# A metaformer kernel: a block's rows are turned ahead of the convolution, and the convolution runs two pairs behind

## The chip, the cores and the metric

The kernel runs on one core of a Trainium2 chip. Its metric is the device time of one execution in microseconds, and less is better. The core has TensorE (PE in the profile, its weight loads PEld), VectorE (DVE), ScalarE (ACT), GpSimd (POOL) and SyncE (SP), each with a queue of its own that it works off in order. They wait for one another by semaphores only.

## The reference, cut to what matters

```python
# x: (4, 256, 64, 64), all float32
x = x + deform_conv(layernorm_over_channels(x))
t = tokens(x)                       # 16384 tokens of 256 channels
t = t + moe(layernorm(t))           # moe has its own residual: out = tokens + ...
...
def deform_conv(x):
    pout = conv3x3(x, p_weight) + p_bias        # 27 channels: 18 offsets, 9 masks
    py, px = base + offsets                     # one point for each of 9 taps
    sampled = bilinear(x, py, px) * sigmoid(mask)
    return einsum('bckhw,ock->bohw', sampled, weight) + bias
def moe(tokens):                                # 8 experts, top 2
    for e in range(8):
        h = gelu(tokens @ w1[e] + b1[e]); y = h @ w2[e] + b2[e]
        out = out + combine[:, e:e+1] * y
```

## The kernel before, in words

**Groups and iterations.** The 16384 tokens are 32 groups of 512 tokens (4 tiles of 128). The kernel is a software pipeline: in iteration i several stages run on different groups. A (group i) loads, normalizes and turns the channels, P (i - 2) computes the offsets, B (i - 8) samples and convolves, M (i - 9) normalizes and routes, R (i - 10) gives each token its place among the experts' rows, O and W collect and store finished groups (the list `JOINS` says in which iteration). Iterations 8 to 39 have stage B. Those from 40 on have none and are the tail.

**Steps.** An iteration has 18 steps j, one for each pair of samples (4 tiles times 9 taps are 36 samples of 128 tokens). Step j of stage B is this, on each engine:

- GpSimd gathers sample n into a ring of 8 patches (L581), 128 rows of 4 KB, when sample n - 8 is blended.
- ScalarE in `keep_pair(j)` copies the turned pair from PSUM to `sampT` (L678). The ring `sampT` has two places (`TRING = 2`), so the copy waits until the convolution of pair j - 2 is done. Then it scales the first corner of both samples of pair j + 3 (`first_corner`, L671).
- VectorE blends the other three corners of pair j (L886, six instructions). After them come the things that hang on certain steps: `finish_tile`, `channel_stats`, `norm_tiles`, `mix_tile`, `sum_block`.
- TensorE in `transpose_pair(j)` turns the pair (L1168, four transposes) and then in `convolve_pair(j - 1)` convolves the pair before it (L1192, eight matmuls).

**Blocks.** The experts' work is 326 blocks of 128 rows, each for one expert. They belong to ten chunks of 2 to 4 groups. `plan()` gives the step at which each block begins (`BEGINS`): in stage B's time two steps out of three begin one (steps with step % 3 of 0 or 1), in the tail every step. For a block that begins in step s, SyncE fetches its rows at s - 2 (L469) and TensorE turns them (`take_block`, L1203, two transposes). ScalarE copies them to `zinT` (L701), after its `keep_pair` and `first_corner` of the same step, and copies the next block's first weights (L696). TensorE multiplies (`hidden_block`, L1212, eight matmuls), and ScalarE applies gelu (L708). At s + 1 TensorE multiplies by the second weights into the single bank `ps_y` (`result_block`, L1234, four matmuls). At s + 4 VectorE adds the rows (`sum_block`, L920) and at s + 5 SyncE stores them (L475). `result_block` waits for the `sum_block` of the block before, as both use `ps_y`. The number of a block's expert is read into registers for four blocks at a time (`expert_of`), on TensorE in the first `result_block` that needs it.

TensorE's order within a step is thus: turn the pair, convolve, take a block, result of the block before, hidden, and then the work of the other stages at their steps. ScalarE's order is: keep the pair, first corners, take a block, next weights, gelu, the others.

**GpSimd's other work.** Between the gathers of one iteration stand eight scatters of rows to the experts (`spread`, L534, samples 13 to 20), four that fill ends where a chunk is over (L541, samples 21 to 24), and eight gathers of finished rows (`collect`, L555, every second sample from 21 on). VectorE uses the collected rows in `mix_tile` at steps 10, 12, 14 and 16.

Of the kernel before, what the change touches and what calls it, by code (L numbers as in the profile page):

```python
# [58 lines left out]
ZRING, WRING, HRING, YRING = 5, 2, 2, 3  # L59
LOADS = 4  # L60


# [18 lines left out]
def plan():  # L81


    begins, joins, step = [], [], -1
    last_b = FIRST[-1] + LAG_B
    for c, n in enumerate(CHUNKS):
        ready = (FIRST[c] + n - 1 + LAG_R) * PAIRS + 12
        for _ in range(BLOCKS[c]):
            step = max(step + 1, ready)
            while step // PAIRS < last_b and step % 3 == 2:  # L90
                step += 1
            begins.append(step)
        done = (step + PAIRS - 1) // PAIRS
        for _ in range(n):
            joins.append(max(done, joins[-1] + 1 if joins else 0))
    return begins, joins


BEGINS, JOINS = plan()
FETCH, RESULT, SUMMED, STORED = -2, 1, 4, 5  # L100


def build(nc, groups, xg, conv_w, conv_b, off_w, off_b, router_w, w1, b1, w2, b2,
# [8 lines left out]
    with ctx:  # L112
# [236 lines left out]

        last = max(JOINS[-1] + 1, (BEGINS[-1] + STORED) // PAIRS) + 1  # L350

# [19 lines left out]
        def block_at(i, j, phase):  # L371

            return begins_at.get(i * PAIRS + j - phase)

# [12 lines left out]
        def block_bank(b):  # L387

            return ps_t[1] if b % 2 and BEGINS[b] >= (groups + LAG_B) * PAIRS else ps_f

# [17 lines left out]
        def _(sp):  # L408
# [49 lines left out]
            def body(i, on):  # L458
# [18 lines left out]
                for j in range(PAIRS):  # L477
                    if j == 0 and on["A"]:
                        bring_in(a)
                    if (b := block_at(i, j, STORED)) is not None:  # L480
                        store_block(b)
                    if (b := block_at(i, j, FETCH)) is not None:
                        fetch_block(b)
                    if j == 10 and on["A"]:
                        keep_table(a)
                    if j == 16 and on["X"]:
                        sp.wait_ge(s_xb_used, x)
                        sp.dma_start(xb[:], xg[x]).then_inc(s_xb, 16)
                    if j == 7 and on["W"]:
                        o = JOINS.index(i - 1)  # L490
                        sp.wait_ge(s_o, CC * o + CC)
                        sp.dma_start(out[o], outT[:]).then_inc(s_out, 16)
# [11 lines left out]
        def _(pool):  # L504
# [14 lines left out]
            def body(i, on):  # L519
# [58 lines left out]
                for s in range(SAMP):  # L578
                    n = SAMP * g + s
                    pool.wait_ge(s_samp, count(n - GRING + 1))  # L580
                    nc.gpsimd.indirect_dma_start(  # L581
                        patch[:, n % GRING], None, table,
                        bass.IndirectOffsetOnAxis(idx_ring[:, g % RING, s:s + 1], 0)).then_inc(s_patch[n % GRING], 16)
                    if 13 <= s < 13 + SLOTS and on["R"]:
                        spread(s - 13)
                    if s == 17 and on["M"]:
                        rsqrt_tiles()
                    if s == 19 and on["A"]:
                        rsqrt_channels(a)
                    if 21 <= s < 21 + ZROWS // ZDMAS and chunk_over:  # L590
                        fill_ends(s - 21)
                    if 21 <= s < 21 + 2 * SLOTS and s % 2 and on["O"]:
                        collect((s - 21) // 2)

# [5 lines left out]
        def _(act):  # L600
# [58 lines left out]
            def body(i, on):  # L659
# [20 lines left out]
                def expert_of(b):  # L680

                    if b not in experts:
                        c = chunk_of_block(b)
                        till = min(b + LOADS, BLOCK0[c + 1])
                        act.wait_ge(s_blk, c + 1)
                        _, got = nc.values_load_multi_w_load_instructions(
                            block_e[0:1, b:till], engines=[mybir.EngineType.Activation], min_val=0, max_val=E - 1)
                        experts.update(zip(range(b, till), got))
                    return experts[b]

                def first_weights(b):
# [3 lines left out]
                    act.wait_ge(s_h, count(b - WRING + 1))  # L695
                    nc.scalar.copy(w1e[:, b % WRING].unsqueeze(1), w1s[:, bass.ds(e, 1)]).then_inc(s_w1e, 1)  # L696

                def take_block(b):
# [16 lines left out]
                for j in range(PAIRS):  # L715
# [8 lines left out]
                    if j == 9 and on["P"]:  # L724
                        squash_mask(p)
                    if (b := block_at(i, j, 0)) is not None:
                        if b == 0:
                            first_weights(b)
                        take_block(b)
                        if b + 1 < NBLOCKS and chunk_of_block(b + 1) == chunk_of_block(b):  # L730
                            first_weights(b + 1)
                        hidden_block(b)
                    if (b := block_at(i, j, FETCH)) is not None and b and b in BLOCK0:
                        first_weights(b)
# [31 lines left out]
        def _(dve):  # L766
# [102 lines left out]
            def body(i, on):  # L869
# [178 lines left out]
                for j in range(PAIRS):  # L1048
# [16 lines left out]

                    if j == 3 and on["M"]:
                        finish_tile(TILES - 1, m)
                    if j == 4 and on["A"]:
# [3 lines left out]
                    if j == 8 and on["P"]:  # L1072
                        for _ in take_offsets(p):
                            pass
                    if on["B"] and j in (8, 12, 17):
                        finish_tile((8, 12, 17).index(j), g)
                    if j == 9 and on["A"]:
# [9 lines left out]
        def _(pe):  # L1087
# [66 lines left out]
            def body(i, on):  # L1154
# [16 lines left out]

                def convolve_pair(j):
                    pe.wait_ge(s_sampT, PAIRS * g + j + 1)
                    for h in range(2):
                        t, k = tile_of(2 * j + h)
                        dst = ps_conv[t % 2][:, 0:C]
                        if k == 0:

                            pe.wait_ge(s_x1, count(TILES * g + t - 1))
                            if g == 0:  # L1180

                                pe.wait_ge(s_a_raw, 2 * LAG_B)
                            if t == 0:
                                pe.wait_ge(s_xb, 16 * g + 16)
                            for cc in range(CC):
# [30 lines left out]
                def expert_of(b):  # L1216

                    if b not in experts:
# [3 lines left out]
                        _, got = nc.values_load_multi_w_load_instructions(  # L1222
                            block_e[0:1, b:till], engines=[mybir.EngineType.PE], min_val=0, max_val=E - 1)
                        experts.update(zip(range(b, till), got))
# [14 lines left out]
                for j in range(PAIRS):  # L1239
                    if on["B"]:  # L1240
                        transpose_pair(j)
                        if j:
                            convolve_pair(j - 1)
                    if (b := block_at(i, j, 0)) is not None:
                        take_block(b)
                    if (b := block_at(i, j, RESULT)) is not None:
                        result_block(b)
                    if (b := block_at(i, j, 0)) is not None:
                        hidden_block(b)
# [45 lines left out]
                    if j in (3, 5) and on["W"]:  # L1295
# [11 lines left out]
                        ins.then_inc(s_o_t, 1)  # L1307
                if on["B"]:
                    convolve_pair(PAIRS - 1)

            prologue(bring_in, back, offsets)
# [59 lines left out]
```

## Time and profile before

| | |
|---|---|
| median of 3 runs | 3098.19 us (3097.29 to 3101.39) |
| the profiled execution | 3098.65 us, span 3096.7 us |
| busy: PE, DVE, ACT, POOL | 84%, 69%, 49%, 63% of the span |
| moved by DMA | 868 MB, mean 280 GB/s |
| mean granted TensorE clock | 0.945 of full speed |

Stage B runs from 105 to 2833 us of the span. An iteration that begins 12 blocks takes 82 to 90 us, and there are 21 of these. The tail is what lies behind 2833 us. A matmul's end is modelled, so the distance from start to start is what a group of matmuls really takes. A number in square brackets behind a row of the timeline is the engine's idle time before it, and what ended it.

### The profile page before, as it was taken

The numbers are of one execution on the slowest core, as the hardware profiler recorded it, in microseconds if no ns is written. First come the engines' busy times: TensorE is split into PE (matmuls) and PEld (weight loads), VectorE is DVE, ScalarE is ACT, GpSimd is POOL, SyncE is SP. The second block draws the span as 40 slices with busy tenths as digits, with TensorE's granted clock in tenths as the row PEclk, the third lists the DMA queues.
The fourth block names the chain that finished last, engine by engine and source line by source line (L and its number), as shares of the span: only waits on it lengthen the run. The fifth ranks groups of instructions, "written<-read, shape, count | busy, mean of one in ns | idle before, by whom it ended". The sixth has DMA issues, their size and how long they took to land.

```text
span 3096.7 us, 54155 instructions
## 1 busy us (share of the span) xinstructions
PE 2602.5 (84%) x14164; PEld 2107.1 (68%) x14164; DVE 2144.1 (69%) x6795; ACT 1501.9 (49%) x3547; POOL 1940.9 (63%) x1842
## 2 busy tenths in 40 slices
PE   6687878987888979889799888999788888988776
PEld 3476657775777757777677767777677777776662
DVE  4787867677677777768677777778677777774322
ACT  3444435553555535555455535555355455554441
POOL 2577766567766576666766677666767676664314
PEclk9899889998999989999899989999899999999895
DMA  5998878888888878888888878898888898985433
GB/s 166 346 333 306 316 273 281 305 272 280 313 311 308 286 271 302 300 286 290 316 302 299 292 265 312 309 319 294 288 292 302 288 320 297 311 293 196 142 113 119
DMA packets 344289, 868.16 MB, mean 280 GB/s; under 512 B 45868, under 2 KB 162740, under 8 KB 343864
## 3 DMA queue, kind: packets, MB, share of 16 engines
q0 software_dynamic: 193664, 684.44, 63.2%
q1 hardware_dynamic: 150328, 180.28, 17.3%
q8 instruction: 123, 2.02, 0.3%
q14 instruction: 174, 1.43, 0.1%
HBM read 723.90 MB, written 140.65 MB: 279 GB/s over the span
## 4 chain that ended last, share of the span: by engine, by line
PE 58%; DVE 11%; POOL 9%; issue 9%; DMA 7%; ACT 4%; SPq 1%; ACTq 0%; POOLq 0%; DVEq 0%
PE ps_conv L1192 19%; PE ps_y L1234 10%; PE ps_f L1212 10%; DVE samp L886 6%; PE ps_t L1168 5%; DMA patch<-patch_table,idx_ring 5%; POOL patch L581 5%; PE ps_m L1125 4%; POOL z_rows L534 3%; PE ps_n L1304 2%; PE ps_f L1203 2%; ACT zinT L701 2%; PE ps_n L1267 1%; PE ps_n L1301 1%; ACT samp L671 1%
## 5 line engine op out<-in xcount | busy, mean ns | idle before, releaser
L886 DVE SCALAR_TENSOR_TENSOR samp<-patch,w_ring,samp 128x256 f32<-128x256 f32 x3456 | 1503.4, 478 | 432.3 <-ACT samp L671 428.7
L581 POOL DMA_INDIRECT patch<-patch_table,idx_ring x1152 | 1242.0, 1078 | 759.1 <-DVE samp L886 501.7
L1192 PE MATMUL ps_conv<-convw,sampT 128*128 128x256 f32 x4608 | 1156.6, 394 | 71.9 <-ACT sampT L678 71.5
L1192 PEld LDWEIGHTS ps_conv<-convw,sampT 128*128 128x128 f32 x4608 | 864.6, 199 | 180.8 <-ACT sampT L678 81.6
L671 ACT ACTIVATE samp<-patch,w_ring 128x256 f32<-128x256 f32 x1152 | 541.7, 512 | 347.8 <-DMA patch<-patch_table,idx_ring 344.2
L678 ACT COPY sampT<-ps_t 128x512 f32<-128x512 f32 x576 | 337.5, 586 | 336.7 <-PE ps_t L1168 335.0
L1234 PE MATMUL ps_y<-w2s,hT 128*128 x1304 | 357.9, 398 | 164.3 <-DVE yout L920 90.3
L1212 PE MATMUL ps_f<-zinT,w1e 128*128 128x128 f32 x2400 | 338.2, 285 | 104.7 <-ACT zinT L701 104.7
L1212 PEld LDWEIGHTS ps_f<-zinT,w1e 128*128 128x128 f32 x2400 | 309.1, 195 | 148.4 <-ACT zinT L701 140.3
L1168 PE MATMUL ps_t<-ident,samp 128*128 128x128 f32 x2304 | 365.3, 283 | 42.2 <-DVE samp L886 42.0
L1234 PEld LDWEIGHTS ps_y<-w2s,hT 128*128 128x128 f32 x1304 | 229.0, 192 | 239.0 <-issue 218.2
L534 POOL DMA_INDIRECT z_rows<-z,slot x256 | 302.8, 1183 | 114.4 <-issue 77.6
L555 POOL DMA_INDIRECT ygot<-y_rows,yslot x256 | 264.6, 1034 | 159.2 <-DVE acc L1045 78.8
L1168 PEld LDWEIGHTS ps_t<-ident,samp 128*128 128x128 f32 x2304 | 284.8, 147 | 116.2 <-DVE samp L886 53.2
L708 ACT ACTIVATE hT<-ps_f,b1s 128x128 f32<-128x128 f32 x600 | 187.7, 363 | 295.3 <-PE ps_f L1212 294.5
L696 ACT COPY w1e<-w1s 128x512 f32 x326 | 203.1, 623 | 115.8 <-PE ps_f L1212 72.6
L920 DVE SCALAR_TENSOR_TENSOR yout<-zin,ps_y 128x256 f32<-128x256 f32 x326 | 153.5, 471 | 124.4 <-PE ps_y L1234 119.1
L1125 PE MATMUL ps_m<-chan,offw 128*96 128x512 f32 x384 | 176.8, 599 | 0.0
L701 ACT COPY zinT<-ps_f 128x256 f32<-128x256 f32 x300 | 111.1, 370 | 118.9 <-PE ps_f L1203 118.6
L1042 DVE TENSOR_SCALAR acc<-ygot,share,mv_b 128x256 f32<-128x256 f32 x128 | 53.4, 417 | 112.2 <-DMA ygot<-y_rows,yslot 69.4
L1203 PE MATMUL ps_f<-ident,zin 128*128 128x128 f32 x600 | 115.4, 274 | 2.1 <-DMA zin<-z_rows 2.1
L1125 PEld LDWEIGHTS ps_m<-chan,offw 128*96 128x96 f32 x384 | 62.8, 167 | 75.7 <-issue 72.9
(158 smaller groups left out, 2032.3 us busy)
## 6 DMA issues: line engine op xcount, KB each, us to landing
zin<-z_rows SPq DMA_DIRECT2D x326, 136.0 KB
y_rows<-yout SPq DMA_DIRECT2D x326, 128.0 KB
patch_table<-xt SPq DMA_DIRECT2D x96, 256.0 KB
patch<-patch_table,idx_ring POOLq DMA_INDIRECT x1152, 6.2
xb<-xg SPq DMA_DIRECT2D x34, 512.0 KB, 6.8
out<-outT SPq DMA_DIRECT2D x32, 512.0 KB, 4.7
xa<-xg SPq DMA_DIRECT2D x26, 512.0 KB, 8.5
patch_table<-acc SPq DMA_DIRECT2D x16, 256.0 KB
```

Of the source, the lines that this page charges most:

```text
L534: nc.gpsimd.indirect_dma_start(z_rows, bass.IndirectOffsetOnAxis(slot[:, r, choice, t:t + 1], 0), z[:, r % 2, t], None).then_inc(s_scat[r ...
L555: nc.gpsimd.indirect_dma_start(ygot[:, choice, t], None, y_rows[c], bass.IndirectOffsetOnAxis(yslot[:, o, choice, t:t + 1], 0)).then_inc(s ...
L581: nc.gpsimd.indirect_dma_start(patch[:, n % GRING], None, table, bass.IndirectOffsetOnAxis(idx_ring[:, g % RING, s:s + 1], 0)).then_inc(s_ ...
L671: nc.scalar.activation(samp[:, n % SRING], patch[:, n % GRING, 0:C], ACT.Copy, scale=w_ring[:, gg % RING, 0, s:s + 1]).then_inc(s_first, 1)
L678: nc.scalar.copy(sampT[:, j % TRING], ps_t[j % 2][:]).then_inc(s_sampT, 1)
L696: nc.scalar.copy(w1e[:, b % WRING].unsqueeze(1), w1s[:, bass.ds(e, 1)]).then_inc(s_w1e, 1)
L886: ins = nc.vector.scalar_tensor_tensor(samp[:, n % SRING], src, w_ring[:, g % RING, c, s:s + 1], samp[:, n % SRING], ALU.mult, ALU.add)
L1125: ins = nc.tensor.matmul(ps_m[0:96], offw[:, cc, ky].rearrange("p x o -> p (x o)"), src, start=(n == 0), stop=(n == 5))
L1168: ins = nc.tensor.transpose(ps_t[j % 2][:, h, cc], samp[:, (2 * j + h) % SRING, cc * PT:(cc + 1) * PT], ident[:])
L1192: ins = nc.tensor.matmul(dst, sampT[:, j % TRING, h, cc], convw[:, k, cc], start=False, stop=(k == TAPS - 1 and cc == CC - 1), skip_group_ ...
L1212: ins = nc.tensor.matmul(block_bank(b)[:, 1, fc], w1e[:, b % WRING, cc, fc * PT:(fc + 1) * PT], zinT[:, b % WRING, cc], start=(cc == 0), s ...
L1234: ins = nc.tensor.matmul(ps_y[:], hT[:, b % HRING, fc], w2s[:, bass.ds(e, 1), fc].rearrange("p o c -> p (o c)"), start=(fc == 0), stop=(fc ...
```

## The change

On TensorE `take_block` moves ahead of the convolution, and in step j the convolution is now that of pair j - 2. The last two pairs of a group are convolved in steps 0 and 1 of the next iteration, and `finish_tile` follows them by moving to steps 9, 13, 0 and 4. The number of the expert is read behind the convolution. The compiler's run-time bound checks on the number are left out. `TRING` and ScalarE's `keep_pair` are as before.

`plan()` lets a chunk's blocks begin six steps later. In the tail a block begins only every third step, and its parts stand further apart, each with a lag for blocks in stage B's time and one for the tail. GpSimd's collects move to the front of the iteration, its scatters to the back half, and the fills among them. By the plan 55 blocks in place of 51 begin in the tail (271 in place of 275 before it). The last joins are in iterations 47, 49 and 50 where they were in 46, 47 and 48.

```diff
+COLLECT_AT = (1, 3, 5, 8, 10, 12, 14, 17)
+SPREAD_AT = (19, 21, 23, 26, 28, 30, 32, 35)
+FILL_AT = (20, 25, 29, 33)
...
-        ready = (FIRST[c] + n - 1 + LAG_R) * PAIRS + 12
+        ready = (FIRST[c] + n - 1 + LAG_R + 1) * PAIRS
...
-            while step // PAIRS < last_b and step % 3 == 2:
+            while step % 3 == 2 if step // PAIRS < last_b else step % 3:
                 step += 1
             begins.append(step)
-        done = (step + PAIRS - 1) // PAIRS
+        done = (step + (9 if step // PAIRS < last_b else 0) + PAIRS - 1) // PAIRS
...
-FETCH, RESULT, SUMMED, STORED = -2, 1, 4, 5
+FETCH, BEGUN, HIDDEN, RESULT, SUMMED, STORED = (-2, -5), (0, 0), (0, 4), (1, 8), (4, 9), (5, 10)
+OPENING, WEIGHTS_NEXT = (-2, -1), (0, 1)
+NUMBERED = (0, 6)
...
+def is_late(b):
+    return BEGINS[b] >= (FIRST[-1] + LAG_B) * PAIRS
...
+        def blocks_at(i, j, phase):
+            found = [begins_at.get(i * PAIRS + j - phase[late]) for late in range(2)]
+            return [b for late, b in enumerate(found) if b is not None and is_late(b) == late]
...
# GpSimd
-                    if 13 <= s < 13 + SLOTS and on["R"]:
-                        spread(s - 13)
-                    if s == 17 and on["M"]:
+                    if s in COLLECT_AT and on["O"]:
+                        collect(COLLECT_AT.index(s))
+                    if s == 18 and on["M"]:
                         rsqrt_tiles()
-                    if s == 19 and on["A"]:
+                    if s == 20 and on["A"]:
                         rsqrt_channels(a)
-                    if 21 <= s < 21 + ZROWS // ZDMAS and chunk_over:
-                        fill_ends(s - 21)
-                    if 21 <= s < 21 + 2 * SLOTS and s % 2 and on["O"]:
-                        collect((s - 21) // 2)
+                    if s in SPREAD_AT and on["R"]:
+                        spread(SPREAD_AT.index(s))
+                    if s in FILL_AT and chunk_over:
+                        fill_ends(FILL_AT.index(s))
...
# ScalarE: in stage B's time the order stays; in the tail the parts stand apart
+                def next_weights(b):
+                    if b + 1 < NBLOCKS and chunk_of_block(b + 1) == chunk_of_block(b):
+                        first_weights(b + 1)
...
-                    if (b := block_at(i, j, 0)) is not None:
+                    if (b := block_at(i, j, BEGUN)) is not None:
                         if b == 0:
                             first_weights(b)
                         take_block(b)
-                        if b + 1 < NBLOCKS and chunk_of_block(b + 1) == chunk_of_block(b):
-                            first_weights(b + 1)
+                        if not is_late(b):
+                            next_weights(b)
+                    if (b := block_at(i, j, HIDDEN)) is not None:
                         hidden_block(b)
...
# VectorE
-                    if j == 3 and on["M"]:
-                        finish_tile(TILES - 1, m)
+                    if j in (0, 4) and on["M"]:
+                        finish_tile(2 + j // 4, m)
...
-                    if on["B"] and j in (8, 12, 17):
-                        finish_tile((8, 12, 17).index(j), g)
+                    if j in (9, 13) and on["B"]:
+                        finish_tile((9, 13).index(j), g)
...
# TensorE
                     if on["B"]:
                         transpose_pair(j)
-                        if j:
-                            convolve_pair(j - 1)
-                    if (b := block_at(i, j, 0)) is not None:
+                    if (b := block_at(i, j, BEGUN)) is not None:
                         take_block(b)
+                    if j >= 2 and on["B"]:
+                        convolve_pair(g, j - 2)
+                    if j < 2 and on["M"]:
+                        convolve_pair(m, PAIRS - 2 + j)
+                    if (b := block_at(i, j, NUMBERED)) is not None:
+                        expert_of(b)
                     if (b := block_at(i, j, RESULT)) is not None:
                         result_block(b)
-                    if (b := block_at(i, j, 0)) is not None:
+                    if (b := block_at(i, j, HIDDEN)) is not None:
                         hidden_block(b)
...
-                if on["B"]:
-                    convolve_pair(PAIRS - 1)
```

## Rows read from the trace of the kernel before

**Rows 1.** Busy time by stretch: us, engines with (x instructions), clock, DMA share, GB/s

```profile
893.30:983.30 90.00, 80.75 (x470) 66.44 (x468) 65.80 (x208) 48.78 (x118) 58.70 (x57) 1.00 0.87 304
1611.70:1701.90 90.20, 80.73 (x470) 66.48 (x468) 65.75 (x207) 48.78 (x118) 58.54 (x57) 1.00 0.85 300
1432.80:1521.60 88.80, 70.35 (x343) 56.32 (x342) 67.02 (x225) 36.59 (x82) 66.43 (x61) 0.87 0.81 287
105.00:165.00 60.00, 47.85 (x231) 37.96 (x232) 52.15 (x150) 30.00 (x64) 41.76 (x37) 0.88 0.94 350
2833.00:3021.00 188.00, 145.84 (x858) 119.81 (x858) 50.16 (x150) 82.62 (x226) 51.42 (x54) 0.95 0.39 123
3021.00:3096.70 75.70, 48.66 (x114) 18.98 (x112) 20.76 (x49) 12.21 (x21) 38.03 (x40) 0.52 0.37 120
```

**Rows 2.** Waits of TensorE, 893.3 to 983.3 us: total us, times, longest

```profile
PE ps_f L1212 <- ACT zinT L701: 3.8, 6, 1.5
PE ps_y L1234 <- DVE yout L920: 2.7, 3, 1.4
PE ps_y L1234 <- issue: 2.7, 3, 1.0
```

**Rows 3.** Timeline of TensorE, 939.7 to 953 us: start, us, group, idle before

```profile
939.79 0.66 PE L1168 MATMUL ps_t<-ident,samp 128*128 128x128 f32 x4
940.28 1.89 PE L1192 MATMUL ps_conv<-convw,sampT 128*128 128x256 f32 x8
942.01 0.38 PE L1203 MATMUL ps_f<-ident,zin 128*128 128x128 f32 x2
942.86 1.16 PE L1212 MATMUL ps_f<-zinT,w1e 128*128 128x128 f32 x8 [0.46 <-ACT zinT L701]
943.85 0.60 PE L1168 MATMUL ps_t<-ident,samp 128*128 128x128 f32 x4
944.29 1.89 PE L1192 MATMUL ps_conv<-convw,sampT 128*128 128x256 f32 x8
946.02 0.38 PE L1203 MATMUL ps_f<-ident,zin 128*128 128x128 f32 x2
947.40 1.13 PE L1234 MATMUL ps_y<-w2s,hT 128*128 x4 [1.00 <-issue]
948.37 1.05 PE L1212 MATMUL ps_f<-zinT,w1e 128*128 128x128 f32 x8
949.26 0.60 PE L1168 MATMUL ps_t<-ident,samp 128*128 128x128 f32 x4
```

**Rows 4.** Timeline of ScalarE, 944 to 950 us

```profile
944.16 0.62 ACT L708 ACTIVATE hT<-ps_f,b1s 128x128 f32<-128x128 f32 x2 [0.83 <-PE ps_f L1212]
944.67 0.59 ACT L678 COPY sampT<-ps_t 128x512 f32<-128x512 f32 x1
945.13 0.93 ACT L671 ACTIVATE samp<-patch,w_ring 128x256 f32<-128x256 f32 x2
946.44 0.37 ACT L701 COPY zinT<-ps_f 128x256 f32<-128x256 f32 x1 [0.38 <-PE ps_f L1203]
```

**Rows 5.** Waits of the whole span, and the costliest groups of VectorE (mean ns)

```profile
PE ps_y L1234 <- issue: 47.1, 55, 2.3
...
L886 DVE SCALAR_TENSOR_TENSOR samp<-patch,w_ring,samp 128x256 f32<-128x256 f32 x3456 | 1503.4, 478 | 432.3 <-ACT samp L671 428.7 <-issue 1.1
L920 DVE SCALAR_TENSOR_TENSOR yout<-zin,ps_y 128x256 f32<-128x256 f32 x326 | 153.5, 471 | 124.4 <-PE ps_y L1234 119.1 <-DMA y_rows<-yout 5.2
L910 DVE TENSOR_SCALAR z<-x,mv_b,rs_b 128x256 f32<-128x256 f32 x128 | 45.5, 418 | 0.0
```

**Rows 6.** Wait of VectorE, 1432.8 to 1521.6 us, and the timeline of GpSimd there

```profile
DVE acc L1042 <- DMA ygot<-y_rows,yslot: 9.9, 3, 5.3
...
1458.34 5.66 POOL L534 DMA_INDIRECT z_rows<-z,slot  x1 [0.30 <-issue]
```

**Rows 7.** Timeline of TensorE in the tail, 2961 to 2964.9 us

```profile
2961.04 1.13 PE L1234 MATMUL ps_y<-w2s,hT 128*128 x4 [0.69 <-ACT hT L708]
2962.01 1.05 PE L1212 MATMUL ps_t<-zinT,w1e 128*128 128x128 f32 x8
2962.90 0.38 PE L1203 MATMUL ps_f<-ident,zin 128*128 128x128 f32 x2
...
2964.00 1.13 PE L1234 MATMUL ps_y<-w2s,hT 128*128 x4 [0.72 <-ACT hT L708]
```

**Rows 8.** Timeline of TensorE among the last joins, 3039 to 3050.6 us

```profile
3039.54 1.01 PE L1293 MATMUL ps_n<-ident,comb 128*8 128x128 f32 x4 [0.82 <-ACT outT L760]
...
3050.46 0.37 PE L1293 MATMUL ps_n<-ident,comb 128*8 128x128 f32 x1 [0.82 <-ACT outT L760]
```

**Rows 9.** Clock by stretch, and TensorE's timeline ahead of the second

```profile
2944.00:2948.00 4.00, 3.10 (x18) 2.47 (x17) 0.62 (x2) 0.62 (x2) 1.89 (x2) 1.00 0.44 136
2949.30:2952.70 3.40, 2.92 (x12) 2.44 (x12) 0.70 (x2) 1.66 (x5) 2.13 (x3) 0.51 0.36 111
...
2949.09 1.87 PE L1212 MATMUL ps_t<-zinT,w1e 128*128 128x128 f32 x8 [1.05 <-ACT zinT L701]
```

More of the change, by code:

```diff
@@ L60 @@
 LOADS = 4
+CLAMPED = "list_blocks counts experts from 0 and takes the minimum with E - 1"
+COLLECT_AT = (1, 3, 5, 8, 10, 12, 14, 17)
+SPREAD_AT = (19, 21, 23, 26, 28, 30, 32, 35)
+FILL_AT = (20, 25, 29, 33)
 def constant_columns():
@@ L348, in build @@
         N_PAD = 4 * TABLES
-        last = max(JOINS[-1] + 1, (BEGINS[-1] + STORED) // PAIRS) + 1
+        last = max(JOINS[-1] + 1, (BEGINS[-1] + STORED[1]) // PAIRS) + 1
         def active(i):
@@ L371, in block_at @@
         def block_at(i, j, phase):
-            return begins_at.get(i * PAIRS + j - phase)
+            return next(iter(blocks_at(i, j, phase)), None)
+        def blocks_at(i, j, phase):
+            found = [begins_at.get(i * PAIRS + j - phase[late]) for late in range(2)]
+            return [b for late, b in enumerate(found) if b is not None and is_late(b) == late]
         def chunk_of_block(b):
@@ L387, in block_bank @@
         def block_bank(b):
-            return ps_t[1] if b % 2 and BEGINS[b] >= (groups + LAG_B) * PAIRS else ps_f
+            return ps_t[1] if b % 2 and is_late(b) else ps_f
         def before_in_bank(b):
@@ L481, in body @@
                         store_block(b)
-                    if (b := block_at(i, j, FETCH)) is not None:
+                    for b in blocks_at(i, j, FETCH):
                         fetch_block(b)
@@ L686, in expert_of @@
                         _, got = nc.values_load_multi_w_load_instructions(
-                            block_e[0:1, b:till], engines=[mybir.EngineType.Activation], min_val=0, max_val=E - 1)
+                            block_e[0:1, b:till], engines=[mybir.EngineType.Activation], min_val=0, max_val=E - 1,
+                            skip_runtime_bounds_check_because=CLAMPED)
                         experts.update(zip(range(b, till), got))
@@ L729, in body @@
                         take_block(b)
-                        if b + 1 < NBLOCKS and chunk_of_block(b + 1) == chunk_of_block(b):
-                            first_weights(b + 1)
+                        if not is_late(b):
+                            next_weights(b)
+                    if (b := block_at(i, j, HIDDEN)) is not None:
                         hidden_block(b)
-                    if (b := block_at(i, j, FETCH)) is not None and b and b in BLOCK0:
+                    if (b := block_at(i, j, WEIGHTS_NEXT)) is not None and is_late(b):
+                        next_weights(b)
+                    if (b := block_at(i, j, OPENING)) is not None and b and b in BLOCK0:
                         first_weights(b)
@@ L1170, in transpose_pair, with convolve_pair @@
                     ins.then_inc(s_trans, 1)
-                def convolve_pair(j):
-                    pe.wait_ge(s_sampT, PAIRS * g + j + 1)
+                def convolve_pair(gg, j):
+                    pe.wait_ge(s_sampT, PAIRS * gg + j + 1)
                     for h in range(2):
@@ L1177, in convolve_pair @@
                         if k == 0:
-                            pe.wait_ge(s_x1, count(TILES * g + t - 1))
-                            if g == 0:
+                            pe.wait_ge(s_x1, count(TILES * gg + t - 1))
+                            if gg == 0:
                                 pe.wait_ge(s_a_raw, 2 * LAG_B)
                             if t == 0:
-                                pe.wait_ge(s_xb, 16 * g + 16)
+                                pe.wait_ge(s_xb, 16 * gg + 16)
                             for cc in range(CC):
@@ L1222, in expert_of @@
                         _, got = nc.values_load_multi_w_load_instructions(
-                            block_e[0:1, b:till], engines=[mybir.EngineType.PE], min_val=0, max_val=E - 1)
+                            block_e[0:1, b:till], engines=[mybir.EngineType.PE], min_val=0, max_val=E - 1,
+                            skip_runtime_bounds_check_because=CLAMPED)
                         experts.update(zip(range(b, till), got))
```

## The prediction, made before the changed kernel was run

> **What bounds the kernel now.** I read the busy time by stretch first, since averages over the whole span mix stages. An iteration with 12 blocks has TensorE busy for 80.75 of 90.00 us at full clock [rows 1]; the second such row, 700 us later, is the same to 0.02 us, and the plan has 21 of these iterations. VectorE has 66 us of work there, ScalarE 49, GpSimd 59. TensorE's waits come next [rows 2]: 9.2 us of idle in all, 3.8 for ScalarE's copy `zinT`, 2.7 for VectorE's `sum_block`, 2.7 for "issue", the reading of experts' numbers. The timeline shows TensorE's groups packed start to start [rows 3]. So TensorE's queue sets the pace, and a microsecond put into it costs a microsecond.
>
> The DMA engines are busy for 0.87 of that iteration at 304 GB/s, but for 0.94 at 350 GB/s in an early one of 60 us [rows 1]; they are near a bound, not at it. An iteration between chunks (3 blocks, 88.80 us) is another case: TensorE 70, but GpSimd 66.43 us in 61 instructions, and each DMA issue has a pause of 0.30 us ahead of it [rows 1, 6], together some 84 of 88.80. GpSimd bounds these; there are 8. The tail is 188 us with blocks and 75.7 us with joins alone, at clock 0.52 [rows 1].
>
> **A block's step in stage B.** From start to start [rows 3]: turning a pair 0.44 (943.85 to 944.29), convolving 1.73 (944.29 to 946.02), with its last end 1.89 behind its start, hidden 0.89 (948.37 to 949.26), result 0.97 at most (947.40 to 948.37), 0.87 when nothing waits. Taking a block is two of the four equal transposes, 0.22. A step that takes a block with no result in it lasts 943.85 - 939.79 = 4.06, of which the wait for `zinT` is part. A step with a result too lasts 0.44 + 1.73 + 0.22 + 0.87 + 0.89 = 4.15. The shown one lasts 5.41, since it holds a reading of experts' numbers, whose price is 5.41 - 4.15 = 1.26.
>
> After the change the order is turn, take, convolve pair j - 2, result, hidden. The `zinT` copy could now run under the convolution. But ScalarE's queue has `keep_pair(j)` and two first corners ahead of that copy, and `keep_pair(j)` waits for pair j - 2, as `sampT` has two places. Before, pair j - 2 was convolved a step earlier; now it is convolved in this very step, behind `take_block`. What is queued behind the waiting instruction is just the copy that TensorE needs next. From ScalarE's rows [rows 4]: keep starts at 944.67, first corners at 945.13, and they leave the engine free 0.93 - 0.10 later, so `zinT`, 0.37 long, ends 0.46 + 0.83 + 0.37 = 1.66 behind keep's start. With 0.08 and 0.06 for the two semaphores, hidden starts 1.80 behind the convolution's end. The step is 0.44 + 0.22 + 1.89 + 1.80 + 0.89 = 5.24. The result fits into the stall. Cost: 1.18 for each step without, 1.09 for each with a result. At 6 + 6 in each of 21 iterations: 126 x 1.18 + 126 x 1.09 = **+286**. If ScalarE came to `keep_pair` late anyway, this would be less; but its gelu ends 944.78, 0.93 behind the step's start [rows 3, 4], where the convolution would end at 2.55. So both ends are near: 250 to 300.
>
> **Reading the experts' numbers** now stands behind the convolution and ahead of the stall. "issue" took 47.1 us in 55 waits [rows 5], nearly all in stage B: **-50**, between 0 (the reading delays hidden as well) and -70 (55 x 1.26).
>
> **The wait of `result_block` for `sum_block`.** With blocks in two steps running, the second's result in step J waits for VectorE's sum at the end of step J + 2, which needs the first corners that ScalarE scales in step J - 1. These now end 2.55 + 0.08 + 0.46 + 0.93 = 4.02 behind that step's start. Six blend instructions start 0.5 apart (0.478 each) and a sum takes 0.47 [rows 5], so the sum ends near 7.4 with nothing between, and the result is due at 5.24 + 0.44 + 1.73 = 7.41. Nothing is to spare, where before there was over 1 us. Anything VectorE does between blend and sum at steps 4, 7, 10, 13 and 16 now lands on TensorE: two finish_tiles, the statistics, norm_tiles (4 x 0.418), two mixes, 8 us in all by like instructions. Already 2.7 is waited [rows 2]. I take +5 an iteration, **+105**, between 0 (VectorE runs further ahead) and 9 (+190).
>
> **The gathers' stretches.** Collecting ahead of mixing removes VectorE's 9.9 us wait in an iteration between chunks, and spacing the scatters removes a scatter that held GpSimd for 5.66 us where the others take about 1 [rows 6]. GpSimd's count of DMAs stays, so its some 84 us of 88.80 leave about 5 each: 8 x 5 and a little in iterations 10 to 12, **-45** (0 to -90). Fetching, storing and the `xb` load keep their margins of two to five steps.
>
> **The tail.** A block costs 2964.00 - 2961.04 = 2.96 us, and 0.7 of it is the wait for gelu [rows 7]. Taking, hidden and result of three blocks in turn remove that wait: 0.22 + 0.89 + 0.87 = 1.98 at least. A fetch must now come back within two blocks' time of the sum that frees its place, and numbers are read every four blocks: I take 2.4. 55 x 2.4 = 132 in place of 51 x 2.96 = 151. Five more joins are worked in among them, at about 3.6 us of TensorE each, +18, so 188 becomes 187, and I leave it at 188 or 189. Behind the last block stand two joins where seven took 3050.46 - 3039.54 = 10.9 each [rows 8]: about 14 until the first collected rows are mixed, 2 x 10.9 and the output, 38 in place of 75.7. That is -37, and four blocks fewer in stage B are -9: **-46** (-20 to -70).
>
> **Sum.** 286 - 50 + 105 - 45 - 46 = +250 on the profiled 3098.65 us, 3349; the median of the runs is 0.5 us lower, which I ignore.
>
> **Rivals.**
>
> Forecast, 0.72: the copy behind the waiting `keep_pair` stalls each block's step. 3349, for itself 3230 to 3450.
>
> The stall also lowers TensorE's clock, 0.12. It idles 1.80 us in each step without a result. In the tail one wait of 1.05 us behind thin work was followed by 3.4 us at 0.51, 1.2 GHz, where a hidden group took 1.87 in place of 1.05, while the stretch before stood at 1.00 [rows 9]. Priced at 0.8 us twice a stalled step: 126 x 1.6 = +200, 3550. Against it: the rows of the packed iterations stand at 1.00 with waits of 0.5 to 1.0 us in them [rows 1 to 3].
> The Trainium skill warns of just this ("TensorE: Matmul & The Clock Gate", section "A second HAM failure mode: psum-queue depth-cycling"): small idles between groups of matmuls can let the clock swing between its two levels. By that rule it would come out at this rival's time, by the packed rows of this trace alone at the forecast's; the one fall shown agrees with the rule.
>
> ScalarE's wait is hidden, 0.08: this ends on the other side. If ScalarE reached `keep_pair(j)` only after the convolution's end, the copy would be ready as intended. Then the stalls vanish, 21 x 3.8 = 80 of old waits go as well, and 3098 - 80 - 50 - 45 - 46 = 2877; with half of it, 2990. It decides from a ScalarE that is 1.6 us later in each step (2.55 - 0.93) than its rows show [rows 4]; ScalarE is idle for 41 of 90 us [rows 1], which speaks against it.
>
> Gains large, costs small, 0.08: gathers' stretches -90, tail -70, numbers -70, no wait for sums: 3098.65 + 286 - 230 = 3155.
>
> **How the numbers follow.** About 0.2% is what a measurement can tell from no change. The range from 3170 to 3500 holds most of the forecast (0.68), a third of the clock rival, and half of the last: 0.76, and what is left lies on both sides. Faster 0.07 and same 0.02 are the third rival and a part of a mixture with it; slower is the rest, 0.91.
>
> **What would show it.** In an iteration of 12 blocks: about 103 us in place of 90; TensorE's wait of L1212 for `zinT` up from 3.8 to over 12 us; ScalarE's wait for L678 ended by the convolution L1192, not by L1168; no "issue" ahead of L1234; more wait for `yout`. No wait of L1192 for `sampT`. VectorE's wait for `ygot` gone between chunks, and no scatter over 3 us. In the tail 2.4 us a block with no wait for `hT`, and two joins behind the last. The prediction is wrong if an iteration of 12 blocks stays at 90 us, which would mean that ScalarE's queue has slack that I don't see, or that the two-place ring is not what holds the copy.

## The result, and the profile after

The changed kernel takes 3401.57 us (median of 4 runs, 3397.51 to 3407.76) where the kernel before takes 3098.13 us. The ratio is 1.0979 with a 95% interval of 1.096 to 1.0998. It is slower by 303 us; forecast were 251 us, with a range from 3170 to 3500 us. The profiled execution has a span of 3400.0 us. Stage B ends at 3158 us in place of 2833 (+325), and what follows takes 242 us in place of 264 (-22).

The busy time of the changed kernel by stretch, with the columns of [rows 1]. The first is an iteration of 12 blocks, the second an iteration between chunks, the last two are the tail with blocks and with joins alone. By `plan()` 21 iterations begin 12 blocks in the changed kernel; before, 17 begin 12 and four begin 11.

```profile
1448.60:1554.50 105.90, 84.65 (x469) 66.80 (x468) 66.19 (x207) 49.06 (x118) 53.92 (x56) 0.98 0.77 259
1963.20:2051.70 88.50, 71.03 (x385) 56.22 (x384) 68.00 (x227) 40.13 (x91) 58.30 (x56) 0.98 0.80 268
3158.00:3362.90 204.90, 178.62 (x1015) 134.74 (x1014) 68.62 (x194) 102.35 (x261) 82.16 (x86) 0.94 0.49 154
3362.90:3400.00 37.10, 13.84 (x33) 5.39 (x30) 7.39 (x17) 3.50 (x6) 15.11 (x16) 0.57 0.27 88
```

An iteration of 12 blocks went from 90 to 106 us [rows 1]. The engines have the same instructions within one or two, and VectorE and ScalarE are busy for the same time within 0.4 us. TensorE's busy time rose from 80.75 to 84.65 us with one matmul fewer, in part because it now stands idle behind a convolution: that group's last end is 1.89 us behind its start, and before the next group followed at 1.73 us. The DMA engines' share fell from 0.87 to 0.77, and the clock is at 0.98. So what was added is mainly time in which everything waits. TensorE's waits in that iteration (us in total, times, longest), which answer to [rows 2]:

```profile
PE ps_f L1240 <- ACT zinT L726: 16.6, 12, 1.9
PE ps_y L1263 <- DVE yout L948: 3.1, 4, 1.4
PE ps_f L1231 <- ACT hT L733: 1.4, 3, 0.5
```

And ScalarE's largest there, with its wait for the same copy before (893.3 to 983.3 us) behind it:

```profile
ACT sampT L698 <- PE ps_conv L1220: 40.7, 18, 5.5
ACT sampT L678 <- PE ps_t L1168: 11.2, 3, 4.9
```

All 18 copies to `sampT` (L698, `keep_pair`) now wait for the convolution L1220. Before, three of them waited, and for the turned pair. The timeline shows how that reaches TensorE. TensorE in the changed kernel, to be laid beside [rows 3]:

```profile
1462.60 0.60 PE L1196 MATMUL ps_t<-ident,samp 128*128 128x128 f32 x4
1463.04 0.38 PE L1231 MATMUL ps_f<-ident,zin 128*128 128x128 f32 x2
1463.25 1.89 PE L1220 MATMUL ps_conv<-convw,sampT 128*128 128x256 f32 x8
1466.94 1.16 PE L1240 MATMUL ps_f<-zinT,w1e 128*128 128x128 f32 x8 [1.79 <-ACT zinT L726]
1467.93 0.60 PE L1128 MATMUL ps_m<-ident,xa 128*128 128x128 f32 x4
1468.37 0.60 PE L1196 MATMUL ps_t<-ident,samp 128*128 128x128 f32 x4
1469.01 0.41 PE L1231 MATMUL ps_f<-ident,zin 128*128 128x128 f32 x2
1469.25 1.89 PE L1220 MATMUL ps_conv<-convw,sampT 128*128 128x256 f32 x8
1470.98 1.03 PE L1263 MATMUL ps_y<-w2s,hT 128*128 x4
1472.94 1.16 PE L1240 MATMUL ps_f<-zinT,w1e 128*128 128x128 f32 x8 [0.93 <-ACT zinT L726]
1473.93 0.27 PE L1128 MATMUL ps_m<-ident,xa 128*128 128x128 f32 x1
```

ScalarE over the first of these steps, which answers to [rows 4]:

```profile
1465.24 0.59 ACT L698 COPY sampT<-ps_t 128x512 f32<-128x512 f32 x1 [3.48 <-PE ps_conv L1220]
1465.72 0.91 ACT L691 ACTIVATE samp<-patch,w_ring 128x256 f32<-128x256 f32 x2
1466.53 0.36 ACT L726 COPY zinT<-ps_f 128x256 f32<-128x256 f32 x1
```

The convolution ends at 1463.25 + 1.89 = 1465.14. ScalarE has been idle for 3.48 us and starts `keep_pair` at 1465.24, then two first corners, then the block's rows, which have been ready since 1463.42. `hidden_block` starts at 1466.94, which is 1.80 behind the convolution's end, and the step takes 1467.93 - 1462.60 = 5.33 us. With a result in it, it takes 1473.93 - 1468.37 = 5.56 us. Before, the two took 4.06 and 4.15 us without a reading.

TensorE's largest waits over the whole span of the changed kernel:

```profile
PE ps_f L1240 <- ACT zinT L726: 422.0, 275, 10.8
PE ps_y L1263 <- DVE yout L948: 109.3, 97, 7.2
PE ps_t L1196 <- DVE samp L914: 108.4, 63, 15.2
PE ps_f L1231 <- ACT hT L733: 34.4, 72, 0.6
```

And those of the kernel before that answer to them:

```profile
PE ps_f L1212 <- ACT zinT L701: 104.7, 144, 4.7
PE ps_y L1234 <- DVE yout L920: 90.3, 70, 6.0
PE ps_conv L1192 <- ACT sampT L678: 71.5, 32, 5.0
PE ps_t L1168 <- DVE samp L886: 42.0, 16, 14.2
```

The wait for `zinT` grew by 317 us, more than the whole loss. The convolution no longer waits for `sampT` (71.5 us before). That is no gain: TensorE now waits ahead of turning the pair instead, 66 us more than before. Of its 108.4 us there, 60.9 lie ahead of 500 us, where few blocks have begun.

### The profile page after: what moved, and what is told of

Its sections match the earlier page's. It is cut to its first block, busy times and chain, and to the rows that moved or that the text cites. A ratio compares the mean times of both kernels' runs of the same rounds, so it can differ in the third digit from the quotient of the medians.

```text
span 3400.0 us, 52825 instructions
## 1 busy us (share of the span) xinstructions
PE 2627.4 (77%) x14164; PEld 2065.9 (61%) x14164; DVE 2152.6 (63%) x6795; ACT 1512.6 (44%) x3547; POOL 1833.0 (54%) x1842
## 4 chain that ended last, share of the span: by engine, by line
PE 49%; DVE 15%; issue 11%; ACT 9%; POOL 7%; DMA 5%; ACTq 2%; SPq 0%; DVEq 0%; POOLq 0%
PE ps_conv L1220 18%; DVE samp L914 8%; PE ps_f L1240 8%; ACT samp L691 6%; PE ps_y L1263 6%; PE ps_m L1153 4%; POOL patch L601 4%; DMA patch<-patch_table,idx_ring 4%; PE ps_t L1196 4%; PE ps_f L1231 2%; PE ps_n L1337 2%; ACT zinT L726 2%; DVE yout L948 1%; PE ps_n L1300 1%; POOL z_rows L554 1%
## 5 line engine op out<-in xcount | busy, mean ns | idle before, releaser
L601 POOL DMA_INDIRECT patch<-patch_table,idx_ring x1152 | 1178.6, 1023 | 1198.0 <-DVE samp L914 941.4
L1220 PE MATMUL ps_conv<-convw,sampT 128*128 128x256 f32 x4608 | 1139.5, 389 | 0.0
L1220 PEld LDWEIGHTS ps_conv<-convw,sampT 128*128 128x128 f32 x4608 | 854.0, 197 | 95.2
L698 ACT COPY sampT<-ps_t 128x512 f32<-128x512 f32 x576 | 336.6, 584 | 1043.8 <-PE ps_conv L1220 1043.5
L1240 PE MATMUL ps_f<-zinT,w1e 128*128 128x128 f32 x2384 | 349.3, 290 | 422.0 <-ACT zinT L726 422.0
L1240 PEld LDWEIGHTS ps_f<-zinT,w1e 128*128 128x128 f32 x2384 | 294.5, 194 | 531.9 <-ACT zinT L726 531.9
L1196 PE MATMUL ps_t<-ident,samp 128*128 128x128 f32 x2304 | 368.7, 284 | 108.6 <-DVE samp L914 108.4
L1263 PE MATMUL ps_y<-w2s,hT 128*128 x1304 | 353.2, 394 | 110.0 <-DVE yout L948 109.3
L1263 PEld LDWEIGHTS ps_y<-w2s,hT 128*128 128x128 f32 x1304 | 236.3, 192 | 184.2 <-issue 158.6
L575 POOL DMA_INDIRECT ygot<-y_rows,yslot x256 | 250.6, 979 | 156.0 <-issue 71.0
L554 POOL DMA_INDIRECT z_rows<-z,slot x256 | 268.2, 1048 | 83.7 <-issue 77.0
L1231 PE MATMUL ps_f<-ident,zin 128*128 128x128 f32 x596 | 120.6, 285 | 36.8 <-ACT hT L733 34.4
L1231 PEld LDWEIGHTS ps_f<-ident,zin 128*128 128x128 f32 x596 | 71.3, 145 | 66.6 <-issue 63.2
```

The lines of the kernel that those rows point to most:

```text
L554: nc.gpsimd.indirect_dma_start(z_rows, bass.IndirectOffsetOnAxis(slot[:, r, choice, t:t + 1], 0), z[:, r % 2, t], None).then_inc(s_scat[r ...
L575: nc.gpsimd.indirect_dma_start(ygot[:, choice, t], None, y_rows[c], bass.IndirectOffsetOnAxis(yslot[:, o, choice, t:t + 1], 0)).then_inc(s ...
L601: nc.gpsimd.indirect_dma_start(patch[:, n % GRING], None, table, bass.IndirectOffsetOnAxis(idx_ring[:, g % RING, s:s + 1], 0)).then_inc(s_ ...
L698: nc.scalar.copy(sampT[:, j % TRING], ps_t[j % 2][:]).then_inc(s_sampT, 1)
L1196: ins = nc.tensor.transpose(ps_t[j % 2][:, h, cc], samp[:, (2 * j + h) % SRING, cc * PT:(cc + 1) * PT], ident[:])
L1220: ins = nc.tensor.matmul(dst, sampT[:, j % TRING, h, cc], convw[:, k, cc], start=False, stop=(k == TAPS - 1 and cc == CC - 1), skip_group_ ...
```

## The experiments

Each ran beside the kernel before on its own chip, and the ratios are to that. The first four and the next four share one chip each.

**Three places in `sampT`.** The ring is what was said to hold the copy, so this gives it a place more and changes nothing else.

```diff
-TRING = 2
+TRING = 3
```

> The changed kernel with TRING = 3 in place of 2 and nothing else, so that keep_pair(j) waits for pair j - 3, convolved a step earlier, and not for pair j - 2 in the same step. Theory (the copy of a block's rows stands behind a keep_pair that waits for this step's convolution): TensorE's wait of hidden_block for zinT falls from 16.6 us in an iteration of 12 blocks to under 3, the iteration from 106 to about 83 us, and the kernel to about 2890 us (2840 to 2960). Rival one (the clock, or turning the rows ahead of the convolution as such): over 3300 us. Rival two (the late wait of result_block for sum_block is the larger part): 3050 to 3200 us.

Measured: 2957.06 us, ratio 0.9554 (0.9537 to 0.9572). One number takes some 445 us off the changed kernel. The iteration of 12 blocks, and TensorE's waits in it:

```profile
1305.70:1392.00 86.30, 80.43 (x470) 66.23 (x469) 65.81 (x208) 47.97 (x119) 57.17 (x57) 1.00 0.91 314
```

```profile
PE ps_y L1263 <- DVE yout L948: 4.3, 4, 1.5
PE ps_f L1231 <- ACT hT L733: 1.4, 3, 0.5
```

The wait for `zinT` is gone. TensorE's step that takes a block, in this kernel's timeline:

```profile
1317.74 0.60 PE L1196 MATMUL ps_t<-ident,samp 128*128 128x128 f32 x4
1318.18 0.38 PE L1231 MATMUL ps_f<-ident,zin 128*128 128x128 f32 x2
1318.40 1.89 PE L1220 MATMUL ps_conv<-convw,sampT 128*128 128x256 f32 x8
1320.13 1.12 PE L1240 MATMUL ps_f<-zinT,w1e 128*128 128x128 f32 x8
1321.08 0.60 PE L1128 MATMUL ps_m<-ident,xa 128*128 128x128 f32 x4
```

It takes 1321.08 - 1317.74 = 3.34 us in place of 5.33. The forecast's mechanism holds and both rivals named above fall. The iteration is at 86 us, where about 83 were expected: the late sums of 4.3 us are still there.

**The convolution one pair behind, two places.** This removes the same wait the other way.

```diff
-                    if j >= 2 and on["B"]:
-                        convolve_pair(g, j - 2)
-                    if j < 2 and on["M"]:
-                        convolve_pair(m, PAIRS - 2 + j)
+                    if j >= 1 and on["B"]:
+                        convolve_pair(g, j - 1)
+                    if j < 1 and on["M"]:
+                        convolve_pair(m, PAIRS - 1)
```

> The changed kernel with the convolution one pair behind again (convolve_pair(j - 1) in step j, the last pair in step 0 of the next iteration), two places in sampT, the rows still turned ahead of it. keep_pair(j) then waits for pair j - 2 of the step before, so no stall. Theory: as with three places, about 2890 us (2840 to 2960), perhaps a few us more where TensorE waits for sampT. Rival one: over 3300 us. Rival two: 3050 to 3200 us.

Measured: 2967.40 us, ratio 0.9578 (0.9557 to 0.9598), just above the range expected. TensorE's waits from 1320 to 1406 us, about an iteration of 12 blocks, hold none for `zinT` either:

```profile
PE ps_y L1263 <- DVE yout L948: 4.9, 4, 1.7
PE ps_f L1231 <- ACT hT L733: 1.4, 3, 0.5
```

Two pairs behind with two places cost 434 us against this. Two pairs behind with three places may gain up to about 10 us, but the two intervals meet.

**The block's copy ahead of `keep_pair`.** The wait stays, only the block's rows no longer stand behind it.

```diff
+                    if (b := block_at(i, j, BEGUN)) is not None:
+                        if b == 0:
+                            first_weights(b)
+                        take_block(b)
                     if on["B"]:
                         keep_pair(j)
...
                     if (b := block_at(i, j, BEGUN)) is not None:
-                        if b == 0:
-                            first_weights(b)
-                        take_block(b)
                         if not is_late(b):
```

> The changed kernel with one move on ScalarE: the copy zinT of take_block stands ahead of keep_pair and the first corners, TRING = 2 and the convolution two pairs behind as they are. keep_pair still waits for the convolution, but the block's rows no longer stand behind it. Theory: TensorE's wait for zinT vanishes, an iteration of 12 blocks takes 84 to 92 us, the kernel 2890 to 3000 us; what it is above the one with three places is the price of the late first corners (sum_block, blend). Rival (the late first corners, not the copy, cost the time): over 3200 us.

Measured: 3205.36 us, ratio 1.0353 (1.0325 to 1.0381). The theory's range is missed and the rival's is hit. TensorE's waits in an iteration of 12 blocks, which takes 96 us here:

```profile
PE ps_y L1264 <- DVE yout L949: 10.2, 6, 2.3
PE ps_f L1232 <- ACT hT L733: 6.2, 5, 1.3
```

The wait for `zinT` vanished as expected, 196 us of the loss with it. But what still stands behind the waiting `keep_pair` is late all the same. The first corners are late, and so are blend and sum (10.2 us where three places have 4.3). The gelu of the block is late, and with it the bank `ps_f` that the next `take_block` needs (6.2 us where three places have 1.4). So the wait has three victims in ScalarE's queue. When one is rescued, the next two show, 248 us above the kernel with three places. How the 248 us divide between the first corners and gelu was not run.

**Two pairs behind alone.** The kernel before with `convolve_pair(g, j - 2)` in place of `convolve_pair(j - 1)`, the last two pairs in the next iteration, `finish_tile` a step later and GpSimd's two square roots a sample later. The block's rows are turned behind the convolution.

> The kernel before with the convolution two pairs behind alone (finish_tile and GpSimd's two square roots shifted by a step as in the change), the block's rows turned behind it as before, and plan, collects, scatters and tail as before. Theory: the copy zinT is behind keep_pair here too, so a step with hidden lasts 5.02 us in place of 4.06 or 4.15; with readings partly hidden an iteration of 12 blocks takes 97 to 101 us and the kernel 3290 us (3220 to 3350). Rival (turning the rows ahead is what costs): 3100 us, as before.

Measured: 3332.82 us, ratio 1.0765 (1.0739 to 1.079). This one edit costs 237 us on the kernel before. An iteration of 12 blocks takes 101 us, with these waits of TensorE:

```profile
PE ps_f L1212 <- ACT zinT L701: 11.8, 9, 1.7
PE ps_y L1234 <- DVE yout L920: 4.8, 5, 1.5
PE ps_y L1234 <- issue: 2.2, 3, 1.0
```

**TensorE's order of before, all else changed.** One pair behind, and rows turned behind the convolution.

```diff
                     if on["B"]:
                         transpose_pair(j)
-                    if (b := block_at(i, j, BEGUN)) is not None:
-                        take_block(b)
-                    if j >= 2 and on["B"]:
-                        convolve_pair(g, j - 2)
...
+                    if j >= 1 and on["B"]:
+                        convolve_pair(g, j - 1)
...
+                    if (b := block_at(i, j, BEGUN)) is not None:
+                        take_block(b)
```

> The changed kernel with TensorE's order of before: the convolution one pair behind, a block's rows turned behind it. Plan, lags of the tail, GpSimd's placing and the number read behind the convolution are the change's. What is left against the kernel before is then the gathers' stretches, the tail and the reading of numbers. By the forecast's terms this is 3098 - 45 - 46 - 50 = 2957 us; with the tail as the changed kernel's trace has it (-22), 2980. The difference to the kernel with rows turned ahead and the convolution one behind (2967 us) is what turning the rows ahead is worth: by the zinT wait of 3.8 us in 21 iterations at most 80 us, so 2980 to 3050. If turning ahead is worth nothing: 2967.

Measured: 2988.81 us, ratio 0.9667 (0.9639 to 0.9696). All the other edits together gain 3.3%, about 104 us. Turning the rows ahead, with the convolution one pair behind, is worth some 21 us more by the medians and 28 by the ratios, not 80. Of the 3.8 us of `zinT` wait an iteration, 2.8 is left to gain here, and turning ahead brings 1.4 us of a new wait for the bank that gelu still reads. That 3.8 became 2.8 is not owed to the cheaper reading: the kernel before without the checks (below) still waits 3.8 us for `zinT` in such an iteration.

**Three places and the sum directly behind the blend.**

```diff
+                    if (b := block_at(i, j, SUMMED)) is not None:
+                        sum_block(b)
                     if j in (0, 4) and on["M"]:
                         finish_tile(2 + j // 4, m)
...
-                    if (b := block_at(i, j, SUMMED)) is not None:
-                        sum_block(b)
```

> Three places in sampT, and on VectorE sum_block directly behind the blend, ahead of finish_tile, the statistics, norm_tiles and mix_tile of its step. Theory (result_block waits for a sum that stands behind those): the wait of L1263 for yout, 4.3 us in an iteration of 12 blocks with three places, falls to under 1.5, so 21 x 3 = 60 us less than 2957, about 2895 us (2880 to 2930). If the sum is late because its blend is late: 2945 to 2960.

Measured: 2916.81 us, ratio 0.9421 (0.9388 to 0.9455), 40 us less than with three places alone. The wait for `yout` in an iteration of 12 blocks fell from 4.3 to 1.8 us:

```profile
PE ps_y L1263 <- DVE yout L948: 1.8, 2, 1.4
PE ps_f L1231 <- ACT hT L733: 1.4, 3, 0.5
PE ps_f L1240 <- ACT zinT L726: 1.0, 1, 1.0
```

**The same move in the changed kernel,** two places in `sampT`.

> The changed kernel, two places in sampT, with sum_block directly behind the blend. This prices the forecast's term for the late sums (+105 us, of which 3.1 to 4.3 us of wait an iteration are seen). Theory: that wait goes, 3401 - 21 x 3 = 3340 us (3320 to 3370). If VectorE's extras are not what delays the sum: 3390 to 3405.

Measured: 3322.75 us, ratio 1.0746 (1.0704 to 1.0787), 79 us less than the changed kernel by the medians and 72 by the ratios. Late sums do cost TensorE here. The gain is more than the 3.1 us of wait shown for one iteration would give. Over the whole span the wait for `yout` fell from 109.3 by 56 us, while that for `zinT` stayed (422.0 before, 425.5 now):

```profile
PE ps_y L1263 <- DVE yout L948: 53.0, 44, 4.8
```

What makes up the other 16 to 23 us is open.

**Without the run-time bound checks,** in the kernel before, on both engines that read the numbers.

```diff
-                            block_e[0:1, b:till], engines=[mybir.EngineType.PE], min_val=0, max_val=E - 1)
+                            block_e[0:1, b:till], engines=[mybir.EngineType.PE], min_val=0, max_val=E - 1,
+                            skip_runtime_bounds_check_because=CLAMPED)
```

> The kernel before with the run-time bound checks on the experts' numbers left out, the reading at its old place. It tells whether the reading's price (1.26 us each, 50 us forecast) lay in its place or in the checks. Place: the issue wait stays near 1.0 us a reading and the kernel within 10 us of 3098. Checks: the wait halves or more, 3045 to 3075 us.

Measured: 3045.45 us, ratio 0.9853 (0.9816 to 0.9889). The "issue" wait of the result matmuls, 47.1 us in [rows 5], is 2.1 us here. This is that group in the whole span:

```profile
L1237 PE MATMUL ps_y<-w2s,hT 128*128 x1304 | 358.2, 398 | 125.3 <-DVE yout L922 95.6 <-ACT hT L710 26.9 <-issue 2.1
```

The checks were the price, about 47 us by the medians. The new place of the reading was not needed for it. What the new place would do with the checks left in was not run.

**The best: three places, the sum first, and in the tail the collects first.** Where an iteration has no stage B, GpSimd's queue held the last group's square root and scatters ahead of the collects. This is the changed kernel's tail, TensorE first and then VectorE:

```profile
3185.93 1.06 PE L1240 MATMUL ps_f<-zinT,w1e 128*128 128x128 f32 x8
3194.21 2.07 PE L1263 MATMUL ps_y<-w2s,hT 128*128 x4 [7.22 <-DVE yout L948]
```

```profile
3190.23 0.41 DVE L1070 TENSOR_SCALAR acc<-ygot,share,mv_b 128x256 f32<-128x256 f32 x1 [9.19 <-DMA ygot<-y_rows,yslot]
...
3193.49 0.47 DVE L948 SCALAR_TENSOR_TENSOR yout<-zin,ps_y 128x256 f32<-128x256 f32 x1
```

VectorE waits 9.19 us for collected rows, the sum stands behind that, and TensorE waits 7.22 us for the sum. The edit, beside those of the run with three places and the sum first:

```diff
                 if not on["B"]:
+                    if on["O"]:
+                        for k in range(SLOTS):
+                            collect(k)
                     if on["M"]:
                         rsqrt_tiles()
...
-                    if on["O"]:
-                        for k in range(SLOTS):
-                            collect(k)
```

> Three places in sampT, sum_block directly behind the blend, and in the tail GpSimd's eight collects ahead of the square root of M and the scatters of R in its queue. In the changed kernel's tail VectorE waited 28.9 us for ygot and TensorE 15.9 us behind it for yout. Theory (the collects were late as they stood behind work that waits for the last group's statistics): the tail shortens by 8 to 16 us, so 2900 to 2909 us from 2917. Rival (VectorE's routing chain holds the sums in the tail, whatever the collects do): 2914 to 2920. With the collects in front the last group's norm could come later by up to 10 us, which the blocks cover.

Measured: 2906.92 us, ratio 0.9398 (0.9372 to 0.9425). The interval meets that of the kernel without this edit, so the times alone don't tell the two apart. The traces do for the tail: it takes 225 us of the profiled execution in place of 241 in the kernel without this edit, and TensorE's wait for `yout` in it is 3.0 us, VectorE's for `ygot` 11.3 us, in place of 14.6 and 31.2. This is the fastest kernel of the study, 6.0% below the one before.

## Why the prediction was right, and where it was off

**The stalled copy.** The mechanism was right, and the experiments show it from both sides: three places or one pair behind remove it, two pairs behind alone bring it. Hidden was forecast to start 1.80 us behind the convolution's end and does. The size was low. Forecast were steps of 5.24 us, measured 5.33 and 5.56. If all stalled steps are like these two, that is 126 x (1.27 + 1.41) = 338 us in place of 286, by this estimate. Two things were left out. A hidden group behind a wait takes 0.99 us from start to start (1466.94 to 1467.93), and the forecast took the 0.89 of one without a wait, though the kernel before had a row of 0.99 as well (942.86 to 943.85, [rows 3]); that is 0.10 in each step. And with the rows turned directly behind the pair, `take_block` waits for the bank `ps_f`, which the gelu of the block before still reads: 0.20 in the second step shown, 34.4 us over the span.

**Reading the numbers.** Forecast -50 us and the wait did go, but the forecast named its new place as the reason. That reason was wrong or at least not needed: leaving the bound checks out, at the old place, removes it.

**The late sums.** Forecast +105 us with an iteration's wait going from 2.7 to near 8. This step failed: the wait is 3.1 us in the iteration shown and 19 us more over the span. Putting the sum first takes 72 to 79 us off the changed kernel, but that is not the rise over the kernel before, which the forecast priced. The two terms were added as if they were independent. They are not: where the copy is rescued and the rest of the stall stays (the run with the copy first), the wait for `yout` is 10.2 us in an iteration and 234.5 over the span. So the stalls of the first term seem to give VectorE back most of what it lacks; that is argued from these two traces.

**The gathers' stretches.** Forecast -45 us. With TensorE's order of before, stage B ends at 2747 us where without the bound checks alone it ends at 2783: -36 us. That holds the 9 us as well which the forecast took for four blocks fewer, so about -27 stand against -45. The forecast counted eight iterations between chunks, but by `plan()` six begin only three or four blocks (15, 16, 20, 24, 28 and 32), and 6 x 5 would have been -30. The longest scatter, 5.67 us before, is now 2.6, and the wait for `ygot` is gone between chunks. A single gather can still hold GpSimd for 6.41 us (5.21 before).

**The tail.** Forecast -37 us for it, measured -22. Its end is 37.1 us, where 38 were forecast, and a block with nothing beside it takes 2.2 us:

```profile
3311.95 1.03 PE L1263 MATMUL ps_y<-w2s,hT 128*128 x4
3313.02 0.41 PE L1231 MATMUL ps_f<-ident,zin 128*128 128x128 f32 x2
3313.26 1.06 PE L1240 MATMUL ps_t<-zinT,w1e 128*128 128x128 f32 x8
3314.15 1.03 PE L1263 MATMUL ps_y<-w2s,hT 128*128 x4
```

The part with blocks takes 205 us in place of the 188 or 189 forecast. What the term lacked is the wait of 15.9 us for sums behind late collects.

**The rivals.** The clock did not fall in step with the stalls: it is at 0.98 in the iteration shown, with twelve idles of up to 1.9 us, and at 0.96 over stage B, as before the change. What the Trainium skill tells of small idles between groups of matmuls ("TensorE: Matmul & The Clock Gate", section "A second HAM failure mode: psum-queue depth-cycling"), seen there in a bf16 kernel, did not come about in that iteration. ScalarE had no slack that hides the wait: it sat idle for 3.48 us ahead of `keep_pair`.

**The sum.** +250 forecast, +303 measured. The stalled copy was 52 us short by the estimate above, the tail 15 us, and the gathers some 18. With 338, -47, -36 and -22 the sum is +233, so about 70 us are left where 105 stood for the late sums; no run says how much of the 70 they are. Waits that only moved (`sampT` to `samp`) were not priced. That the total came out near is therefore in part luck: terms that were too low stood against one that was too high.

## What to carry to other kernels

When a step is moved later, count the places of every ring that it frees: here a consumer one pair behind ran well with two places, and two pairs behind it needed three, or the producer waited for it within the same step. Then list everything behind the instruction that now waits in its engine's queue; rescuing the first victim leaves the others. Look at what a whole change is worth without its bad part: here all but the order on TensorE gains 3.3%, and one more place in a ring turned a loss of 9.8% into a gain of 4.5%.

## What the runs showed that I had not expected

A run-time bound check on a register read from memory is not free on TensorE. In 84 readings of up to four numbers, an "issue" wait of 47.1 us shrank to 2.1 us when the checks were left out, and the kernel took 1.5% less. Late first corners and a late gelu, with every copy for the blocks on time, cost 248 us, since blend, sum and two single banks (`ps_y`, `ps_f`) hang on them.
